# Gate rows stored two tiles at a time from eight buffers, and part of SyncE's transfers issued by GpSimd

**Profile.** How to read it: one execution, slowest core, us unless ns; L and a number is a source line. 1 busy time by engine, 2 the same in 40 slices (tenths; PEclk the granted TensorE clock), 3 DMA queues, 4 the chain that set the end, 5 groups by cost and what they waited for, 6 DMA issues and landing times.

```text
span 897.3 us, 17122 instructions
## 1 busy us (share of the span) xinstructions
PE 748.5 (83%) x4998; PEld 515.6 (57%) x4999; DVE 673.7 (75%) x1294; ACT 593.8 (66%) x1125; POOL 437.6 (49%) x524
## 2 busy tenths in 40 slices
PE   5544555387788999999999999999999999999974
PEld 4543442165576666666666666666656666666663
DVE  2788978652234988889798897988979888898853
ACT  3478642444456687776877769687696877868752
POOL 5268777000002355654546546455464555645554
PEclk9999997699899999999999999999999999999999
DMA  6567564255666105142240523404234041341410
GB/s 197 192 232 251 206 229 146 70 177 181 210 208 187 55 25 133 38 120 62 82 132 13 137 63 87 125 18 132 58 97 115 29 132 50 106 102 44 109 36 23
DMA packets 78997, 103.29 MB, mean 115 GB/s; under 512 B 12192, under 2 KB 62256, under 8 KB 78896
## 3 DMA queue, kind: packets, MB, share of 16 engines
q1 hardware_dynamic: 72240, 85.79, 33.2%
q0 software_dynamic: 6144, 16.79, 5.8%
q10 hardware_dynamic: 576, 0.26, 0.1%
HBM read 65.45 MB, written 37.36 MB: 115 GB/s over the span
## 4 chain that ended last, share of the span: by engine, by line
PE 48%; ACT 20%; DVE 12%; issue 7%; DMA 5%; SPq 4%; POOL 4%; ACTq 0%; DVEq 0%; POOLq 0%
PE bank L1329 9%; PE bank L1201 9%; PE bank L1196 6%; PE bank L1350 5%; ACT Em L655 4%; ACT xc L604 3%; PE bank L1343 3%; PE bank L1268 3%; DMA gate_scratch<-ffn_gate 3%; ACT L655 2%; ACT L604 2%; DMA ffn_x<-sorted_scratch 2%; ACT xsT L659 2%; POOL sorted_scratch L440 2%; ACT bank L673 2%
## 5 line engine op out<-in xcount | busy, mean ns | idle before, releaser
L926 DVE SCALAR_TENSOR_TENSOR xc<-bank,conv_w_scaled,xc 128x511 f32<-128x511 f32 (+2 forms) x288 | 214.2, 744 | 28.4 <-ACT xc L593 24.8
L509 POOL TENSOR_TENSOR y<-y,sz 128x512 f32<-128x512 f32 x48 | 61.1, 1273 | 175.0 <-DVE y L1068 175.0
L1196 PE MATMUL bank<-xT,w_in 128*128 128x512 f16 x576 | 143.6, 387 | 3.3 <-DVE xc L926 2.7
L1329 PE MATMUL bank<-w_out,y 128*128 128x256 f32 x512 | 122.5, 382 | 5.1 <-DVE BT L991 4.5
L1329 PEld LDWEIGHTS bank<-w_out,y 128*128 128x128 f32 x512 | 97.2, 191 | 24.3 <-DVE BT L991 5.3
L659 ACT ACTIVATE xsT<-bank 128x512 f32<-128x512 f32 x64 | 37.9, 592 | 110.3 <-PE bank L1268 110.2
L465 POOL TENSOR_TENSOR Xw<-xsT,w_all 128x512 f32<-128x512 f32 x48 | 50.0, 1042 | 123.7 <-ACT xsT L659 123.7
L1196 PEld LDWEIGHTS bank<-xT,w_in 128*128 128x128 f16 x576 | 56.9, 99 | 67.8 <-issue 9.0
L1201 PE MATMUL bank<-xT,w_in 128*128 128x512 f16 x372 | 90.5, 379 | 2.6 <-DVE S L1088 1.4
L593 ACT ACTIVATE xc<-bank,conv_bias_all,conv_w_scaled 128x512 f32<-128x512 f32 x96 | 74.2, 773 | 26.9 <-PE bank L1196 26.6
L986 DVE SCALAR_TENSOR_TENSOR Em<-Em,bank 128x1024 f32<-128x1024 f32 x64 | 77.6, 1213 | 9.1 <-ACT Em L655 9.1
(11 more groups left out here) (226 smaller groups left out, 1614.3 us busy)
## 6 DMA issues: line engine op xcount, KB each, us to landing
ea_by_channel<-ea_scratch SPq DMA_DIRECT2D x32, 512.0 KB, 7.2
ffn_x<-sorted_scratch SPq DMA_DIRECT2D x72, 128.0 KB, 2.3
gate_scratch<-ffn_gate SPq DMA_DIRECT2D x72, 128.0 KB, 2.2
xg<-in_L_attn_x SPq DMA_DIRECT2D x16, 512.0 KB, 3.9
xT_scratch<-xTs SPq DMA_DIRECT2D x16, 512.0 KB, 3.0
xT<-xT_scratch SPq DMA_DIRECT2D x16, 512.0 KB, 9.9
xin<-in_L_attn_x SPq DMA_DIRECT2D x16, 512.0 KB, 3.5
out<-ob SPq DMA_DIRECT2D x16, 512.0 KB, 10.6
```

The source lines that it names most:

```text
L926: nc.vector.scalar_tensor_tensor(xc[:, b, u, tap:], bank[u % 2][:, 0:SEQ - tap], cws[:, u, TAPS - 1 - tap:TAPS - tap], xc[:, b, u, tap:], ...
L1196: last = mm(bank[u % 2][:, :], wz[:, w, k, DI + u * P:DI + (u + 1) * P], xT[:, b, a, k, :], start=(i == 0), stop=(i == 3 * KT - 1))
L1329: last = mm(bank[3][:, 2 * P:], y[:, c, k, :], wo[:, k, :], start=(k == 0), stop=(k == ZT - 1))
```

**Starting point.**

- time, median of 3 runs: 899.42 (898.87 to 901.56)
- profiled execution, its own time: 899.3
- its span: 897.3
- busy: PE, DVE, ACT, POOL: 748.5, 673.7, 593.8, 437.6
- 130 to 225: PE busy, granted clock, DMA share: 61.81 of 95.00, 0.85, 0.49
- 225 to 250: the same: 19.97 of 25.00, 0.89, 0.67
- 250 to 270: the same: 17.34 of 20.00, 0.91, 0.70
- 300 to 350: the same: 47.94 of 50.00, 1.00, 0.16
- 180 to 283: moved by DMA: 19.95 MB, 194 GB/s
- store of one gate tile: issue on SyncE, issue to landing (medians): 432 ns, 2.2 (of all 72)
- GpSimd idle before a scatter, put down to "issue": 17.6 in 61 times

**Task.**

```python
def reference(x, ...):                        # x: 16 sequences x 512 tokens x 256
    xn = _layernorm(x)
    s = _L0_attn_ref(xn, ...)                 # a chunked state-space layer, 8 heads, chunks of 128
    g = _silu(_L0_ffn_ref(xn, tile_sigs, W, b))
    return x + s * g

def _L0_ffn_ref(x, tile_sigs, W, b):          # 8 experts, each token takes one
    scores = jnp.einsum('bsd,td->bst', x, jnp.sign(tile_sigs))
    idx = jnp.argmax(scores, axis=-1)
    all_out = jnp.einsum('bsd,tde->bste', x, W) + b[None, None]
    out = jnp.take_along_axis(all_out, idx[:, :, None, None], axis=2)
    return out[:, :, 0, :]
...
            a = dt * A                        # inside _L0_attn_ref
            a_cum = jnp.cumsum(a_c, -1)
            Lmat = jnp.exp(_segsum(a_c))
```

**Patch.** Gate rows go out as one store for two tiles, from eight buffers. The stores of the sums and the six first loads of the main stage are issued by GpSimd after its last scatter. In the first pass GpSimd issues two scatters behind each root in place of three; the others follow after the pass. Two VectorE steps on the running time steps are folded into others, and a copy out of PSUM goes to ScalarE. `Xdt`, `Xw` and `ob` are laid elsewhere in SBUF.

```diff
-SCATTERS = 3
+SCATTERS = 2
+GT = 8
...
-        gt = sbuf(high_stack, "ffn_gate", [P, 4, DM])
+        gt = sbuf(high_stack, "ffn_gate", [P, GT, DM])
...
-            sp.wait_ge(csp_ready, 1)
-            for part in range(PARTS):
-                rows = cs_d[part * H:(part + 1) * H, :].rearrange("h (g c l) -> g c h l", c=P // H, l=P)
-                for g in range(4):
-                    sp.dma_start(rows[g], csp[:, part, g * P:(g + 1) * P]).then_inc(cs_stored, 16)
...
             for n in range(FT):
-                if n == 12:
-                    sp.wait_ge(cs_stored, 16 * 4 * PARTS)
-                    sp.wait_ge(ea_stored, 64)
-                    sp.wait_ge(main_const, 1)
-                if n >= 12 and n % 12 == 0 and n <= 48:
-                    load_rest(0, 0, n // 12 - 1)
                 if n + FG < FT:
                     if n % 2 == 0:
                         word = tile_word(n + FG)
                     sp.wait_ge(fT_done, n + 1)
                     tile_load(n + FG, word)
-                sp.wait_ge(fsilu, n + 1)
-                sp.dma_start(gate_d[n * P:(n + 1) * P, :], gt[:, n % 4, :]).then_inc(g_stored[n % 4], 16)
+                if n % 2:
+                    i = n // 2
+                    sp.wait_ge(fsilu, n + 1)
+                    sp.dma_start(gate_d[2 * i * P:2 * (i + 1) * P, :].rearrange("(i p) d -> p i d", p=P),
+                                 gt[:, 2 * (i % 4):2 * (i % 4) + 2, :]).then_inc(g_stored[i % 4], 16)
...
             for n in range(done, NCH):
                 scatter(n)
 
+            pool.wait_ge(csp_ready, 1)
+            for part in range(PARTS):
+                rows = cs_d[part * H:(part + 1) * H, :].rearrange("h (g c l) -> g c h l", c=P // H, l=P)
+                for g in range(4):
+                    pool.dma_start(rows[g], csp[:, part, g * P:(g + 1) * P]).then_inc(cs_stored, 16)
+            pool.dma_start(xin[:, 0, :, :], x_g[0]).then_inc(seq0_loaded, 16)
+            pool.wait_ge(cs_stored, 16 * 4 * PARTS)
+            pool.wait_ge(ea_stored, 64)
+            pool.wait_ge(main_const, 1)
...
+            for f in range(2):
+                pool.dma_start(csl[0:PARTS * H, 0, f, :], src0).then_inc(seq0_loaded, 16)
...
+            for i in range(2):
+                pool.dma_start(eab[64 * i:64 * (i + 1), 0, :, :], ea_0[i].partition_broadcast(64)).then_inc(seq0_loaded, 16)
+            pool.wait_ge(seq0_loaded, 16 * 6)
...
-            act.wait_ge(cs_copied, 1)
+            act.wait_ge(cs_mm, 1)
+            act.activation(t[2][:, :], bank[3][:, :], ACT.Copy).then_inc(cs_copied, 1)
...
-                    if not (first and r < 4):
-                        act.wait_ge(g_stored[r % 4], 16 * (2 * q + r // 4))
-                    act.activation(gt[:, r % 4, :], f_out(r), ACT.Silu, scale=1.0 / WS).then_inc(fsilu, 1)
+                    if not first and r % 2 == 0:
+                        act.wait_ge(g_stored[r // 2], 16 * q)
+                    act.activation(gt[:, r, :], f_out(r), ACT.Silu, scale=1.0 / WS).then_inc(fsilu, 1)
...
-            link(nc.vector.tensor_scalar(c3(t[0][:, :]), sd_all[:, :, H:2 * H], 1.0 / WS, None, ALU.mult))
-            link(nc.vector.tensor_tensor(c3(t[0][:, :]), c3(t[0][:, :]), bc(dtb[:, :]), ALU.add))
+            link(nc.vector.scalar_tensor_tensor(c3(t[0][:, :]), sd_all[:, :, H:2 * H], 1.0 / WS, bc(dtb[:, :]), ALU.mult, ALU.add))
...
-            link(nc.vector.tensor_scalar(t[0][:, :], t[0][:, :], 0.0, None, ALU.max))
-            link(nc.vector.scalar_tensor_tensor(dt_all[:, :, :].rearrange("p c h -> p (c h)"), t[3][:, :], 2.0, t[0][:, :], ALU.mult, ALU.add))
+            link(nc.vector.scalar_tensor_tensor(dt_all[:, :, :].rearrange("p c h -> p (c h)"), t[0][:, :], 0.0, t[3][:, :], ALU.max, ALU.add))
...
-            dve.wait_ge(cs_mm, 1)
-            nc.vector.tensor_copy(t[2][:, :], bank[3][:, :]).then_inc(cs_copied, 1)
```

More of the change, by code:

```diff
@@ L165, in program @@
         xn = sbuf(ctx, "xn", [P, CPS, DM])
-        ob = sbuf(ctx, "ob", [P, 2, CPS, DM])
+        Xdt = sbuf(ctx, "Xdt", [P, 2, DI])
+        Xw = sbuf(ctx, "Xw", [P, 2, DI])
         fo = sbuf(ctx, "fo", [P, 2, DM])
@@ L171, in program @@
         gin = sbuf(ctx, "gin", [P, 2, CPS, DM])
+        ob = sbuf(ctx, "ob", [P, 2, CPS, DM])
         xin = sbuf(ctx, "xin", [P, 2, CPS, DM])
@@ L176, in program @@
         xsT = sbuf(ctx, "xsT", [P, 2, DI])
-        Xdt = sbuf(ctx, "Xdt", [P, 2, DI])
-        Xw = sbuf(ctx, "Xw", [P, 2, DI])
         eab = sbuf(ctx, "ea_by_channel", [P, 2, ZT, SEQ])
@@ L188, in program @@
         tb_ready, ends_ready, gpos_ready, osum_ready, total_mm = (sem(n) for n in ("tb_ready", "ends_ready", "gpos_ready", "osum_ready", "total_mm"))
-        pads_written = sem("pads_written")
+        pads_written, seq0_loaded = sem("pads_written"), sem("seq0_loaded")
         corrected, bank4_open, seeded = sem("corrected"), sem("bank4_open"), sem("seeded")
@@ L294, in _, with load_rest @@
                 sp.dma_start(sorted_d[bass.ds(row, P), :], zrow[:, :]).then_inc(pads_written, 16)
-            sp.wait_ge(csp_ready, 1)
-            for part in range(PARTS):
-                rows = cs_d[part * H:(part + 1) * H, :].rearrange("h (g c l) -> g c h l", c=P // H, l=P)
-                for g in range(4):
-                    sp.dma_start(rows[g], csp[:, part, g * P:(g + 1) * P]).then_inc(cs_stored, 16)
-            def load_rest(s, b, piece=None):
+            def load_rest(s, b):
                 src = cs_d.rearrange("r (s t) -> s r t", t=SEQ)[s]
                 ea_s = ea_d.rearrange("(k i) (s t) -> s i k t", i=2, t=SEQ)[s]
[L305 to L311, removed]
+                sp.dma_start(xin[:, b, :, :], x_g[s]).then_inc(xin_loaded[b], 16)
+                for f in range(2):
+                    sp.dma_start(csl[0:PARTS * H, b, f, :], src).then_inc(cs_loaded[b], 16)
+                sp.dma_start(csr[PARTS * H:PARTS * (H + 1), b, :, :, :].rearrange("o h c l -> o h (c l)"),
+                             src.rearrange("(o h) t -> o h t", h=H)).then_inc(cs_loaded[b], 16)
                 for i in range(2):
-                    if piece in (None, 2 + i):
-                        sp.dma_start(eab[64 * i:64 * (i + 1), b, :, :], ea_s[i].partition_broadcast(64)).then_inc(ea_loaded[b], 16)
+                    sp.dma_start(eab[64 * i:64 * (i + 1), b, :, :], ea_s[i].partition_broadcast(64)).then_inc(ea_loaded[b], 16)
             tiles = sorted_d.rearrange("(n p) d -> n p d", p=P)
@@ L357, in main_io @@
                     if first:
+                        sp.wait_ge(cs_stored, 16 * 4 * PARTS)
+                        sp.wait_ge(ea_stored, 64)
                         sp.wait_ge(main_const, 2)
@@ L452, in _ @@
                 scatter(n)
+            pool.wait_ge(csp_ready, 1)
[7 more added lines that the diff above has]
+            pool.wait_ge(main_const, 1)
+            src0 = cs_d[:, 0:SEQ]
+            ea_0 = ea_d.rearrange("(k i) (s t) -> s i k t", i=2, t=SEQ)[0]
+            for f in range(2):
+                pool.dma_start(csl[0:PARTS * H, 0, f, :], src0).then_inc(seq0_loaded, 16)
+            pool.dma_start(csr[PARTS * H:PARTS * (H + 1), 0, :, :, :].rearrange("o h c l -> o h (c l)"),
+                           src0.rearrange("(o h) t -> o h t", h=H)).then_inc(seq0_loaded, 16)
+            for i in range(2):
+                pool.dma_start(eab[64 * i:64 * (i + 1), 0, :, :], ea_0[i].partition_broadcast(64)).then_inc(seq0_loaded, 16)
+            pool.wait_ge(seq0_loaded, 16 * 6)
+            pool.sem_inc(xin_loaded[0], 16)
+            pool.sem_inc(cs_loaded[0], 48)
+            pool.sem_inc(ea_loaded[0], 32)
             def products(s, c):
@@ L516, in main @@
                         for r in range(4):
-                            pool.wait_ge(g_stored[r], 16 * (FT // 4))
+                            pool.wait_ge(g_stored[r], 16 * (FT // FG))
                         gather(0, 0, (0, 1, 2, 3), None)
@@ L937, in _ @@
             link(nc.vector.reciprocal(t[2][:, :], t[2][:, :]))
-            link(nc.vector.tensor_tensor(t[1][:, :], t[1][:, :], t[2][:, :], ALU.mult))
-            link(nc.vector.tensor_tensor(t[2][:, :], t[1][:, :], t[1][:, :], ALU.mult))
+            link(nc.vector.scalar_tensor_tensor(t[1][:, :], t[1][:, :], 2.0, t[2][:, :], ALU.mult, ALU.mult))
+            link(nc.vector.scalar_tensor_tensor(t[2][:, :], t[1][:, :], 0.25, t[1][:, :], ALU.mult, ALU.mult))
             link(nc.vector.tensor_scalar(t[3][:, :], t[2][:, :], 1.0 / 15, None, ALU.mult))
```

**Effect.** The edit saved 1.5% of the run time.

The changed kernel took 886.25 us (median of four runs, 885.34 to 887.38) against 899.81 us before; the ratio is 0.9848, 95% interval 0.9826 to 0.9869, so it is 1.5% faster. The profiled execution took 887.09 us, its span is 885.4 us; the execution profiled before took 899.3 us. The forecast was 875 us, with a range of 864 to 887.

A forecast was written before the change was run, and what follows sets the result against it. It took the last scatter to bound the expert stage's start, and stores and SyncE's issuing to slow that stage. Sum: 899.4 - 4 (hand-over) - 22 (stage) + 1.5 (stall), about 875 us, range 864 to 887.

The forecast's parts named there:

- the outcome that was given a chance of 0.02: Whole kernel: time stays the same; the other chances were faster 0.94 and slower 0.04.
- The hand-over, 4 us: Hand-over to the expert stage: last scatter lands near 171, replaces the sums' stores as bound; stage starts about 4 us earlier.
- VectorE's chain: Hand-over: the shortened VectorE chain stays hidden behind the last scatter and the first tile loads; no gain of its own.
- The stage, 22 us: Expert stage, 72 tiles: from 103 us at 1.43 a tile to 81 us at 1.12, 22 less.
- three reasons: Expert stage: six tiles of time for a pair's store, half the store issues, no SyncE breaks; together 22 us.
- The halved issues: Expert stage, SyncE: half the store issues go with paired gate rows; no size of its own within the 22 us.
- Its first reason: Expert stage: ScalarE waits 37.3 us for gate-row stores; eight buffers give a pair's store six tiles of time to land.
- The pace of 1.12 us a tile: Expert stage: 1.12 us a tile, not 0.98, as SyncE still issues per tile and loads land later at some 245 GB/s.
- The breaks for the first loads: Expert stage, SyncE: its five breaks for first loads go; no size of its own within the 22 us.
- The stall on the sums' stores, 1.5 us: Expert stage: VectorE stalls on the sums' stores, issued one by one by GpSimd, giving back 1 or 2 us.
- the way to the slower side: Early expert stage: dear GpSimd issues land sums 30 us late, VectorE holds the stage; near 904 us, slower 0.04.
- The main stage: Main stage, from 282 to the end: keeps its work, its 615 us unchanged.

**Why the prediction was right, and where its sum was wrong.**

The prediction said that the change makes the kernel faster, from 899.4 to 875 us within 864 to 887. It went to 886.3: right in direction, at the edge of the range, with 13.6 us of the 24.4 that were forecast. Two of the four executions (887.09 and 887.38) lie above the range, so that the median is in it owes something to luck. The gain of 1.5% is clear of the noise but under 2%; whoever counts that as no change sees the outcome that was given a chance of 0.02.

The main cause of the measured outcome is the number of transfers that SyncE issues in the expert stage. With everything else of the change kept and gate rows stored one tile at a time from four buffers, the kernel took 898.0 us; with eight buffers and single stores 894.4; with four buffers and pairs 889.1; with both 886.3. So pairs are worth 8.1 to 8.9 of the 13.6 us, and the buffers some 3, where the intervals overlap and the gain is likely rather than shown. SyncE's issue of two loads, two stores and the read of a tile number took 2.70 us for two tiles, 1.35 each; for the 32 pairs of tiles behind which it still loaded others that is 86 of the stage's 101 us, and its four breaks come on top. With one store less it takes 2.18, and TensorE with its 1.19 us a tile is the slower one. The Trainium skill (DMA: Bandwidth & Descriptors, Issuing engines are not separate DMA queues) says that issuing from several engines saves only the sequencer's time, "which is usually small relative to the DMA itself". For one load the trace agrees: 0.34 us of issue, 2.3 us to landing (medians before). For a whole round of the queue it does not: a tile cost SyncE 1.35 us, more than TensorE's 1.19. The loads overlap in flight (after the change tiles follow every 1.16 us although a load lands in 2.2), and SyncE's issues do not, which is why the smaller number counted.

**The hand-over, 4 us.** It was said that two scatters instead of three let the pass end some 4 us earlier, put the last scatter near 168, and make it the bound in place of the twelve stores of the sums, for a stage 4 us earlier. That is what the changed kernel does: the last scatter started at 167.9 and the first expert matmul 4.1 us earlier. The first pass ended 2.9 us earlier by its last root (115.32 to 112.39): with two scatters GpSimd waits 13.5 us for VectorE in the pass, against 1.7, so VectorE took over. But the credit goes to the stores' move from SyncE to GpSimd: with three scatters put back, the first tile started at the same time, 175.3, and the kernel took 884.0 us. VectorE's chain, which is hidden in the changed kernel as was said (it ends at 170.8, TensorE starts at 173.5), was then the bound and ended at 173.4, where it had ended before (173.5); so neither the two scatters nor the folded steps were needed for the earlier start.

**The stage, 22 us.** This is the term that was mis-sized: 22 less were forecast, and from the first expert matmul of tile 1 to that of tile 72 the stage went from 101.3 to 93.0 us, 8.3 less. The prediction gave one sum for three reasons: room for the stores, half the store issues, no breaks. The halved issues were named, but without a price, and they were the reason that held.

- Its first reason was ScalarE's 37.3 us of waits for stores. They went, as foretold, but they were mostly slack: with eight buffers and single stores ScalarE waited for no store, and against four buffers only 3.6 us came of it. SyncE issued a pair of tiles' transfers every 2.69 us there as before, so the tiles came late whether ScalarE waited or not.
- The pace of 1.12 us a tile was taken between 0.98, the distance of two neighbours, and the pace before. TensorE's loop turn was not in it: at each turn, every eighth tile, its program reads the experts of the next eight, and that tile comes 1.9 to 2.4 us after the one before it, with 0.6 to 1.0 us put down to "issue". The measured pace from tile 18 on is 1.16, which costs 2 us.
- The breaks for the first loads (four in number, not the five that were counted) were said to go from SyncE. They did, but the 1.5 MB came back among the first tiles: one tile load landed in 7.0 us beside the load of `xin` and the stores of the sums, another in 9.6 beside two loads of 512 KB issued 0.6 us apart; TensorE stood still, came back at the 1.2 GHz level (granted clock 0.53), and 17 tiles took 30.3 us where 1.12 each would be 19. That is 11 us and the largest part of the miss. With those loads held back until 12, 24, 36 and 48 tiles were done, the kernel took 882.7 us and the same 17 tiles 22.3. That transfers of all issuing engines run on the same 16 DMA engines and interleave is what the same section of the Trainium skill states, and the trace agrees: the tile loads in SyncE's queue took 6.4 us (median) to land while GpSimd's transfers ran, against 2.2 over the whole stage.

**The stall on the sums' stores, 1.5 us.** It did not come, nor did the way to the slower side that had GpSimd's issues several times as dear as a scatter. GpSimd issued the twelve stores in 6.39 us, 0.53 each, less than SyncE's 0.60 plus gaps, and VectorE, which needs the sums stored before it copies its constants, copied them at 179.92, with no wait for the stores in the profile.

**The main stage.** Unchanged was right: 616.4 and 616.9 us from tile 72 to the end.

**What to carry to other kernels.**

Where one queue issues loads and stores in turn, add up its own time for one round, register work between issues too, and compare it with the engine that should set the pace; an engine that waits for its stores may only be the place where this shows. Fewer, larger transfers can then bring more than deeper buffers (8 to 9 us against some 3 here). And when loads are taken out of a busy queue, ask at what moment the new queue will issue them: without a wait that spaces them they go out at once, beside whatever is in flight.

**What the runs showed of the hardware that was not expected.**

- Issuing a plain store of 32 KB (128 rows of 256 bytes) took GpSimd 0.53 us on average (6.39 us for twelve), less than an indirect one of 128 rows (0.96 us and a gap of 0.3).
- One store of 256 KB took 425 ns to issue and 2.5 us to land, one of 128 KB 432 ns and 2.2 us: twice the bytes for the same issue.
- After each eighth tile, where its loop turns and the program reads the next eight experts, TensorE showed 0.6 to 1.0 us of "issue" (5.8 us in 7 times in the changed kernel, 4.3 in 6 before). It is now part of the pace; what it consists of was not looked into.
- A load of 512 KB in flight delayed 128 KB tile loads so that one tile came 2.3 to 2.5 us after the last when GpSimd had issued it alone. Two of them at once made two tiles in a row come 2.9 and 4.4 us after the last in the changed kernel, and one tile 7.6 to 8.2 us after the last in the three kernels with fewer buffers or single stores, where 1.0 is usual.
